# Heads' projection four heads to the 128 partitions with their stacks placed by transfers, and attention three units behind with four buffers

**Profile.** The page is one execution under the profiler, slowest core; times in us unless marked ns, Lnnn a source line. Parts: engine busy times, 40 slices in busy tenths (PEclk is TensorE's granted clock), DMA queues, the critical chain, the costliest instruction groups (busy, mean ns, idle before and its releaser), DMA issues. The chain is left out here.

```text
span 7402.9 us, 197261 instructions
## 1 busy us (share of the span) xinstructions
PE 4432.8 (60%) x57729; PEld 2954.3 (40%) x57760; DVE 6068.5 (82%) x39228; ACT 3312.4 (45%) x19034; POOL 267.4 (4%) x519
## 2 busy tenths in 40 slices
PE   4555555555555555555555555555459677887799
PEld 3444444444444444444444444444334322433344
DVE  8888888888888888888888888888676888887544
ACT  4444444444444444444444444444310135777333
POOL 0000000000000000000000000000000310000111
PEclk6555555555555555555555555555569888999899
DMA  1000000000000000000000000000018100000000
GB/s 47 15 15 15 15 14 15 15 15 15 15 15 15 15 15 14 15 15 15 15 15 15 15 15 15 15 14 6 2 68 288 38 0 2 1 1 1 25 4 6
DMA packets 87613, 161.05 MB, mean 22 GB/s; under 512 B 7415, under 2 KB 17567, under 8 KB 86561
## 3 DMA queue, kind: packets, MB, share of 16 engines
q1 hardware_dynamic: 86561, 148.83, 6.4%
HBM read 146.71 MB, written 2.10 MB: 20 GB/s over the span
## 5 line engine op out<-in xcount | busy, mean ns | idle before, releaser
L491 PE MATMUL lstm_gates<-lstm_h_parts,lstm_wrec 128*128 128x1 f16 x36864 | 1791.5, 168 | 2506.6 <-DVE lstm_h_parts L650 2494.6
L491 PEld LDWEIGHTS lstm_gates<-lstm_h_parts,lstm_wrec 128*128 128x128 f16 x36864 | 1448.3, 107 | 3114.3 <-DVE lstm_h_parts L650 3094.1
L549 ACT ACTIVATE lstm_tanhs<-lstm_gates 128x3 f32<-128x3 f32 x4096 | 716.8, 175 | 2450.1 <-PE lstm_gates L491 2449.6
L491 PE MATMUL lstm_gate_o<-lstm_h_parts,lstm_wrec 128*128 128x1 f16 x12288 | 1254.9, 165 | 0.0
L673 DVE RECIPROCAL lstm_rec<-lstm_dist 128x52 f32<-128x52 f32 (+1 forms) x2560 | 1175.8, 463 | 3.0 <-issue 0.8
L640 DVE TENSOR_TENSOR_SCAN lstm_sums<-lstm_tanhs 128x3 f32<-128x3 f32 x4096 | 702.7, 172 | 536.6 <-ACT lstm_tanhs L549 447.6
L491 PEld LDWEIGHTS lstm_gate_o<-lstm_h_parts,lstm_wrec 128*128 128x128 f16 x12288 | 961.1, 104 | 0.0
L559 ACT ACTIVATE lstm_both_tanh<-lstm_sums 128x1 f32<-128x1 f32 x4096 | 639.1, 156 | 418.5 <-DVE lstm_sums L640 7.2
L514 PE MATMUL lstm_acc<-msg,lstm_wt 128*128 128x128 f32 x2048 | 780.3, 488 | 37.9 <-DVE lstm_wt L681 37.9
L645 DVE TENSOR_SCALAR lstm_guard<-lstm_sums_again 128x1 int32<-128x1 int32 x4096 | 628.6, 153 | 141.4
L554 ACT ACTIVATE lstm_tanh_o<-lstm_gate_o 128x1 f32<-128x1 f32 x4096 | 701.3, 171 | 5.2 <-issue 5.2
(11 more groups left out here) (269 smaller groups left out, 5915.1 us busy)
## 6 DMA issues: line engine op xcount, KB each, us to landing
lstm_ring<-in_adj SPq DMA_DIRECT2D x256, 256.0 KB, 2.7
gnn_ring<-in_adj SPq DMA_DIRECT2D x64, 1024.0 KB, 5.3
w<-in_w SPq DMA_DIRECT2D x2, 1364.0 KB, 8.6
heads_cos<-in_cos SPq DMA_DIRECT2D x32, 64.0 KB, 2.0
heads_sin<-in_sin SPq DMA_DIRECT2D x32, 64.0 KB, 1.9
out<-x SPq DMA_DIRECT2D x8, 256.0 KB, 2.3
w<-in_w SPq DMA_DIRECT2D x2, 512.0 KB
wqk<-in_wqk SPq DMA_DIRECT2D x1, 768.0 KB, 4.0
```

The source lines that it names most:

```text
L491: return nc.tensor.matmul(o, wrec[:, w, g, :], h_parts[:, (n - 1) % NH, k:k + 1], start=False, stop=True, skip_group_check=True)
L549: nc.scalar.activation(tanhs_of_gates, gates[t % 2][:, i, :], ACT.Tanh, scale=unscale).then_inc(tanhs_ready, 1)
```

**Starting point.**

- median of three runs: 7408.36 us (7408.21 to 7410.67)
- the profiled execution's own time: 7404.67 us
- its span in the profile: 7402.9 us
- heads: GpSimd's first and last addition start: 5831.8 and 5946.0 us
- attend: VectorE's first and last low part start: 6249.8 and 6820.9 us
- 5850 to 5950 us (heads): PE, DVE, ACT, POOL busy: 76.56, 97.29, 29.49, 68.32 us
- 6600 to 6700 us (attend): PE, DVE, ACT busy: 85.32, 84.81, 84.00 us

**Task.**

```python
x = x + gnn(layernorm(x), adj)                 # layer 0
x = x + lstm_and_sums(layernorm(x)[None])[0]
x = x + gnn2(layernorm(x), adj)                # layer 1
x = x + ffn(layernorm(x)[None])[0]

def ffn(x):                                    # T=4096, C=128, NH=4, NKV=2, HD=32
    h = rmsnorm(x, ln1_w)
    q = (h @ wq.T).reshape(1, T, NH, HD).transpose(0, 2, 1, 3)
    k = (h @ wk.T).reshape(1, T, NKV, HD).transpose(0, 2, 1, 3)
    v = (h @ wv.T).reshape(1, T, NKV, HD).transpose(0, 2, 1, 3)
    q = q * cos + rotate_half(q) * sin
    k = k * cos + rotate_half(k) * sin
    scores = einsum('bhtd,bhsd->bhts', q, repeat(k, 2)) / sqrt(HD)
    att = softmax(where(causal, scores, -1e30))
    x = x + einsum('bhts,bhsd->bhtd', att, repeat(v, 2)) @ wo.T
    ...
```

**Modification.** In `heads` a unit is now all four query heads, or both key heads twice over, in one product: 16 units in place of 48. High and low parts are made for all 128 partitions in tiles of their own, and the rows of the stacks are placed from there by transfers from SBUF to SBUF of 32 rows each: the high rows of q and all of d_parts on SyncE's queue, the low rows of q and all of k on ScalarE's. Tables come in one transfer each, tiled four times in memory. In `attend` SKEW is 3, and the tiles of high and low parts are four instead of two. The diff, cut:

```diff
-SKEW = 2
+SKEW = 3
...
-    NQK = NHEAD + NKV
     NB = 4
+    NPAIR = NG // 2
     with Phase(nc, "heads") as ph:
         wv = ph.sb("wv", [P, NKV * HD])
         cos = [ph.sb(f"cos{i}", [P, G]) for i in range(2)]
         sin = [ph.sb(f"sin{i}", [P, G]) for i in range(2)]
         rs = [ph.sb(f"rs{i}", [P, G]) for i in range(2)]
         q = [ph.sb(f"q{i}", [P, G]) for i in range(NB)]
-        kept_keys = [ph.sb(f"kept_keys{kv}", [P, G]) for kv in range(NKV)]
-        dif = [ph.sb(f"dif{kv}", [3 * HD, G]) for kv in range(NKV)]
+        kept_keys = [ph.sb(f"kept_keys{i}", [P, G]) for i in range(2)]
+        high = [ph.sb(f"high{i}", [P, G], F16) for i in range(NB)]
+        low = [ph.sb(f"low{i}", [P, G], F16) for i in range(NB)]
+        dif = ph.sb("dif", [NKV * HD, G])
+        dif_high = [ph.sb(f"dif_high{i}", [NKV * HD, G], F16) for i in range(2)]
+        dif_low = [ph.sb(f"dif_low{i}", [NKV * HD, G], F16) for i in range(2)]
         plain = [ph.ps(f"plain{i}", [P, G]) for i in range(2)]
         turned = [ph.ps(f"turned{i}", [P, G]) for i in range(2)]
         vp = [ph.ps(f"vp{i}", [P, TPG, NKV * HD]) for i in range(2)]
@@ -906,13 +909,13 @@
         projected, turned_by, q_ready = ph.sem("projected"), ph.sem("turned_by"), ph.sem("q_ready")
         high_ready, low_ready = ph.sem("high_ready"), ph.sem("low_ready")
         dif_ready, dif_high_ready, dif_low_ready = ph.sem("dif_ready"), ph.sem("dif_high_ready"), ph.sem("dif_low_ready")
+        placed = [ph.sem(f"placed{i}") for i in range(NB)]
+        dif_placed = [ph.sem(f"dif_placed{i}") for i in range(2)]
         v_ready, v_stored, ones_ready = ph.sem("v_ready"), ph.sem("v_stored"), ph.sem("ones_ready")
         block = ph.block()
-        units = [(g, h) for g in range(NG) for h in range(NQK)]
-
-        def stack(n):
-            h = units[n][1]
-            return T.q_parts[h] if h < NHEAD else T.k_parts[h - NHEAD]
+        units = [(g, k) for g in range(NG) for k in range(2)]
+        copies = (16 * 3 * NHEAD, 16 * 3 * NKV)
+        blocks = [slice(i * HD, (i + 1) * HD) for i in range(NHEAD)]
...
+        def slot_free(eng, n):
+
+            if n >= NB:
+                eng.wait_ge(placed[n % NB], copies[units[n][1]] * (n // NB))
 
         @block.sync
         def _(sp):
             sp.dma_start(wv[:, :], T.D["wv"]).then_inc(loaded, 16)
-            for g in range(NG):
-                if g >= 2:
-                    sp.wait_ge(turned_by, NQK * (g - 1))
-                for quad in range(4):
-                    rows = slice(quad * HD, (quad + 1) * HD)
-                    sp.dma_start(cos[g % 2][rows, :], T.D["cos"][:, g * G:(g + 1) * G]).then_inc(tables[g % 2], 16)
-                    sp.dma_start(sin[g % 2][rows, :], T.D["sin"][:, g * G:(g + 1) * G]).then_inc(tables[g % 2], 16)
+
+            def load_tables(g):
+                sp.dma_start(cos[g % 2][:, :], T.D["cos"][:, g * G:(g + 1) * G]).then_inc(tables[g % 2], 16)
+                sp.dma_start(sin[g % 2][:, :], T.D["sin"][:, g * G:(g + 1) * G]).then_inc(tables[g % 2], 16)
+
+            def place_dif(n):
+                if not ends_pair(n):
+                    return
+                i, c = pair(n) % 2, slice(pair(n) * G, (pair(n) + 1) * G)
+                sp.wait_ge(dif_low_ready, pair(n) + 1)
+                for kv in range(NKV):
+                    for to, part in ((0, dif_high), (1, dif_low), (2, dif_high)):
+                        sp.dma_start(T.d_parts[kv][blocks[to], c], part[i][blocks[kv], :]).then_inc(dif_placed[i], 16)
+
+            load_tables(0)
+            load_tables(1)
+            for n, (g, k) in enumerate(units):
+                if k == 0:
+                    sp.wait_ge(high_ready, n + 1)
+                    for h in range(NHEAD):
+                        for to in (0, 1):
+                            sp.dma_start(T.q_parts[h][blocks[to], cols(n)],
+                                         high[n % NB][blocks[h], :]).then_inc(placed[n % NB], 16)
+                elif g + 2 < NG:
+                    sp.wait_ge(turned_by, n + 1)
+                    load_tables(g + 2)
+                place_dif(n - 3)
+            for n in range(len(units) - 3, len(units)):
+                place_dif(n)
+            for i in range(NB):
+                sp.wait_ge(placed[i], copies[i % 2] * (len(units) // NB))
+            for i in range(2):
+                sp.wait_ge(dif_placed[i], copies[1] * (NPAIR // 2))
...
-                nc.tensor.matmul(plain[n % 2][:, :], T.wqk[:, h, 0, :], x, start=True, stop=True)
-                nc.tensor.matmul(turned[n % 2][:, :], T.wqk[:, h, 1, :], x, start=True, stop=True).then_inc(projected, 1)
-                if h == NQK - 1:
+                nc.tensor.matmul(plain[n % 2][:, :], T.wqk[:, k, 0, :], x, start=True, stop=True)
+                nc.tensor.matmul(turned[n % 2][:, :], T.wqk[:, k, 1, :], x, start=True, stop=True).then_inc(projected, 1)
...
-            def low(m):
-
-                rows = low_rows(m)
+            def low_of(m):
+
                 dve.wait_ge(high_ready, m + 1)
-                nc.vector.tensor_tensor(stack(m)[rows, cols(m)], values(m)[rows, :], stack(m)[rows, cols(m)],
+                slot_free(dve, m)
+                nc.vector.tensor_tensor(low[m % NB][:, :], values(m)[:, :], high[m % NB][:, :],
                                         ALU.subtract).then_inc(low_ready, 1)
                 if ends_pair(m):
-                    kv = units[m][1] - NHEAD
-                    if pair(m) >= NKV:
-                        dve.wait_ge(dif_low_ready, pair(m) - NKV + 1)
-                    nc.vector.tensor_tensor(dif[kv][:, :], kept_keys[kv][0:3 * HD, :], values(m)[0:3 * HD, :],
+                    if pair(m) >= 1:
+                        dve.wait_ge(dif_low_ready, pair(m))
+                    nc.vector.tensor_tensor(dif[:, :], kept_keys[pair(m) % 2][0:NKV * HD, :], values(m)[0:NKV * HD, :],
                                             ALU.subtract).then_inc(dif_ready, 1)
 
             def low_of_dif(m):
                 if ends_pair(m):
-                    kv = units[m][1] - NHEAD
-                    d = T.d_parts[kv][HD:2 * HD, pair_cols(m)]
+                    i = pair(m) % 2
                     dve.wait_ge(dif_high_ready, pair(m) + 1)
-                    nc.vector.tensor_tensor(d, dif[kv][HD:2 * HD, :], d, ALU.subtract).then_inc(dif_low_ready, 1)
-
-            for n, (g, h) in enumerate(units):
+                    if pair(m) >= 2:
+                        dve.wait_ge(dif_placed[i], copies[1] * (pair(m) // 2))
+                    nc.vector.tensor_tensor(dif_low[i][:, :], dif[:, :], dif_high[i][:, :],
+                                            ALU.subtract).then_inc(dif_low_ready, 1)
+
+            for n, (g, k) in enumerate(units):
                 b = n % 2
-                if h == 0:
-                    dve.wait_ge(tables[g % 2], (g // 2 + 1) * 8 * 16)
+                if k == 0:
+                    dve.wait_ge(tables[g % 2], (g // 2 + 1) * 2 * 16)
                 dve.wait_ge(projected, n + 1)
                 if n >= 2:
                     dve.wait_ge(q_ready, n - 1)
                 if n >= NB:
                     dve.wait_ge(low_ready, n - NB + 1)
+                if k == 1 and g >= 4 and g % 2 == 0:
+                    dve.wait_ge(dif_ready, g // 2 - 1)
                 if ends_pair(n - NB):
                     dve.wait_ge(dif_ready, pair(n - NB) + 1)
-                if h >= NHEAD and g % 2 == 0 and g >= 2:
-                    dve.wait_ge(dif_ready, pair(n) - NKV + 1)
                 nc.vector.tensor_tensor(values(n)[:, :], plain[b][:, :], cos[g % 2][:, :], ALU.mult)
                 nc.vector.tensor_tensor(rs[b][:, :], turned[b][:, :], sin[g % 2][:, :], ALU.mult).then_inc(turned_by, 1)
                 if n >= 2:
-                    low(n - 2)
-                low_of_dif(n - 4)
+                    low_of(n - 2)
+                low_of_dif(n - 3)
...
+            def place(m):
+
+                if not 0 <= m < len(units):
+                    return
+                b = m % NB
+                act.wait_ge(low_ready, m + 1)
+                if units[m][1] == 0:
+                    for h in range(NHEAD):
+                        act.dma_start(T.q_parts[h][blocks[2], cols(m)], low[b][blocks[h], :]).then_inc(placed[b], 16)
+                else:
+                    for kv in range(NKV):
+                        for to, part in ((0, high), (1, low), (2, high)):
+                            act.dma_start(T.k_parts[kv][blocks[to], cols(m)],
+                                          part[b][blocks[kv], :]).then_inc(placed[b], 16)
+
             def high_of_dif(m):
                 if ends_pair(m):
-                    kv = units[m][1] - NHEAD
+                    i = pair(m) % 2
                     act.wait_ge(dif_ready, pair(m) + 1)
-                    nc.scalar.copy(T.d_parts[kv][0:3 * HD, pair_cols(m)], dif[kv][:, :]).then_inc(dif_high_ready, 1)
-
-            for n, (g, h) in enumerate(units):
```

(99 more changed lines are left out.)

**Predicted.** The prediction took VectorE as the bound of heads, then ScalarE's issue queue, and in attention a ring of waits with no engine full. Savings of 62 (heads), 40 (attention) and 2 us (graph product) took 7408 to 7304 us, range 7268 to 7345.

**Outcome.** Faster: a run takes 1.7% less time than it did.

The changed kernel took 7281.64 us (7278.91 to 7283.71, 4 runs), the kernel before 7409.35 us in the same comparison (7408.21 to 7410.67); the ratio is 0.9827, 95% interval 0.981 to 0.9844, or 127.7 us less. The profiled execution of after has a span of 7280.6 us, 122.3 us less than before's 7402.9 us.

What follows compares the result with a forecast made beforehand.

Steps and rivals of the forecast that it cites:

- both mechanisms: In heads, issuing transfers on ScalarE's queue replaces VectorE as bound; in attention, engines wait in a ring that the change lengthens.
- its term: Attention: four buffers and a skew of 3 were taken to save 40 us.
- theirs: Heads: 16 units in place of 48 were to save 62 us, the stage going from about 130 to about 68 us.
- the attention's ring: Attention: exponentials wait for scores queued behind a product awaiting a low part; three units, four after the change; 40 us saved.
- the floor under the 571 us: Attention: VectorE's total work, about 500 of the 570 us, was said to limit the gain.
- ScalarE's queue of issues: Heads: new bound, about 6.6 us for each of eight groups of 512 rows, 53 us in all.
- The forecast of 68 us: Heads after the change: ScalarE's 53 us, and with fill, landing and the last transfers about 68 us.
- the price of an issue: Heads: SyncE's issues follow each other at 0.46 us; ScalarE's were supposed to cost the same, ten per group, 4.6 us.
- The smaller weight transfer: Graph product: a smaller transfer of weights was to save 2 us.
- The way to end slower: 184 transfers at about 1.2 us make heads' queues need 150 us, attention gains nothing, held by two PSUM buffers: 7430 us; slower 0.03.

**Why the prediction was right, and where its terms were off.**

The forecast was 7304 us with a range of 7268 to 7345; measured were 7281.64 us. The direction, the range and both mechanisms held, but the attention gave 47 us more than its term and the heads 21 us less than theirs. That the sum ends 22 us off is in part luck: the two errors have opposite signs, and the attention's alone, 7304 - 47 = 7257 us, would have left the range.

**The main cause is the attention's ring.** Of the 127.7 us less, 82.9 us are the attention's: with its old form put back under the new projection the kernel took 7364.6 us. The prediction held that ScalarE's exponentials wait for scores which in TensorE's program order stand behind a product waiting for a low part; that was right. Before, TensorE waited 70.8 us for low parts, ScalarE 95.0 us for scores and VectorE 66.8 us for exponentials. After, TensorE waits 3.5 us for low parts, ScalarE 53.7 us for scores, VectorE 6.3 us for exponentials, and VectorE is busy 97.55 of 100 us. Distance and tiles need each other. With four tiles but products two units behind, and the old turns, the attention lasts 556.4 us, 14.7 us less than the 571.1 of before; with the larger distance but two tiles it lasts 668.5 us and the whole kernel is slower than before (7463.7 us). With both but the output projections at their old turns it lasts 507.8 us, with all three 484.1 us. TensorE's granted clock is not what carries it: from 6300 to 6700 us it was 0.93 to 0.98 before and in the form with four tiles alone, and 0.97 to 0.98 in the form that lasts 507.8 us. With the new turns it is 1.00; how much of the last 23.7 us that gives, no run separates.

**The attention's gain was taken too small: 40 us predicted, 87 us in the trace.** The step that failed is the size. VectorE's total of about 500 us was named as the floor under the 571 us, and then a little over half of the room was taken for no reason that a row gave. The ring itself, with the projections at their old turns, gave 63.3 us; the other 23.7 came with the moved turns. The stage even went below 500 us. In the trace of after VectorE's instructions that follow each other overlap: a low part starts at 6600.12 and lasts 1.23 us, the next VectorE instruction starts at 6601.26, 0.09 us before its end. So the sum of their lengths lies above the shortest time of the stage.

**The moved output projections were not in the sum at all.** The diff moves them from units 3, 5, 7, 9 to 5, 7, 9, 11. With everything else new, putting them back costs 23.7 us in the attention and 19.3 us in the whole time: TensorE's wait for the copied heads goes from 8.7 to 33.1 us, on average 3 us more in each of eight waits, because at unit 3 the projection follows at once on the last product of the step before. At the old distance and the old turns that wait was 19.8 us; what the new turns would do there was not run.

**Heads gave 41 us, not 62.** That VectorE's 48 units were the bound (97.29 of 100 us busy), and that ScalarE's queue of issues takes its place, was right. The forecast of 68 us was 53 us for ScalarE's part and 15 us for the fill, the landing and the last transfers. Measured are 89.7 us (first load issued at 5828.6 us to the first product of maxima at 5918.3 us), 72 us for ScalarE's part and 18 for the rest. Of the 19 us by which ScalarE's part is longer, an estimated 14 are the price of an issue: it was taken from loads of tables, 0.46 us apart, but transfers of 32 rows from SBUF to SBUF are 0.64 us apart. Ten of them per group on ScalarE's queue make 80 x 0.18 = 14 us. Their bytes do not count: with half the bytes in all 168 placing transfers the stage, from its first multiplication by a table, kept 78.6 of 81.0 us. With 32 issues fewer on SyncE's queue it fell to 74.9 us and not by the full 20, as ScalarE's copies and issues, 66 us from first to last, hold it. No run had fewer issues on ScalarE's own queue; that this queue closes the stage is read from the traces, in which SyncE stands idle for 5.6 us near the end until ScalarE's last issues and the copy behind them are done. The Trainium skill, Perfetto Trace Analysis, DMA Optimizations, says that where the generation of descriptors is the bottleneck, balancing transfers over the engines that can issue them may help; no run here moved transfers from one queue to the other; taking 32 of them off SyncE's alone gave 6.1 us.

The rest of the miss goes with queues that issue in order and hold up others. Waits of after from 5830 to 5920 us (what waited, for what, us in total, times, longest):

```profile
ACT heads_dif_high L1074 <- issue: 16.6, 4, 6.1
DVE heads_q L1036 <- DMA heads_sin<-in_sin: 15.4, 4, 5.7
PE heads_vp L993 <- ACT v L1050: 15.4, 5, 4.7
```

The loads of the tables stand behind eight or more issues on SyncE's queue, and VectorE waited 15.4 us for them, 8.5 us with 32 issues fewer on that queue; ScalarE's copies stand behind its own issues, 16.6 us before the high part of the differences alone, and TensorE waited for its copies of v. These waits overlap and were not taken apart by a run. TensorE's granted clock in this stage, 1.00 from 5840 to 5900 us before, was 0.76 to 0.83 after, where TensorE is busy 41.4 us of the 60 (48.9 before); what that costs was not separated either.

**The smaller weight transfer saved nothing.** 2 us were predicted in the graph product; from its first to its last product it took 234.1 us before and 234.9 us after.

**The way to end slower did not come.** It supposed 1.2 us for each of 184 small transfers, a count that has 16 loads of tables in it, and no gain in the attention. The median issue is 0.59 us on SyncE and 0.61 us on ScalarE, and the two score buffers did not hold the attention, as VectorE's 97.55 busy us in 100 show.

**What to carry to other kernels.**

Where several engines at 80 to 85% wait for each other in turn, look for the ring through one engine's program order, and enlarge its distance and its buffers together: one without the other gave 15 us here or cost 97 us, both together gave 63 us, and 87 us with the side work moved as well. Side work that waits for the end of a step has to move when the distance grows. When wide instructions are replaced by many small transfers, price an issue by a transfer of the same kind, multiply by the count per queue, and keep loads and copies that others wait for out of the line behind them.

**What the hardware showed that was not expected.**

An issue of a transfer of 32 rows of 1 KB from SBUF to SBUF took 0.59 to 0.61 us at the median and up to 1.7 us, against 0.42 us for a load of 32 rows of 2 KB from memory; halving the bytes left it at 0.59 us. The length goes with what was issued just before: in after a load of a table (128 rows of 2 KB) took 0.43 us behind another load (5829.94 us) and 0.58 to 0.61 us right behind transfers from SBUF to SBUF (5845.99, 5852.42 and 5858.79 us), and the load that followed it 0.43 us again.

In heads, VectorE instructions that read two tensors in SBUF took 0.68 us or up to 1.75 us. The one that makes the differences, in after:

```profile
L1011 DVE TENSOR_TENSOR heads_dif<-heads_kept_keys,heads_q x4: 676/1748/1753, 5853.7 to 5902.0; 64x512 f32<-64x512 f32 x4
```

The three long ones started while a GpSimd addition ran (one at 5887.56 us, beside an addition from 5887.12 us on that lasted 1.64 us; it ended 0.55 us after the addition did), and the last, at 5901.98 us, after GpSimd's last addition had ended at 5900.7 us, took 0.68 us. The Trainium skill, SBUF — State Buffer, in its section on the two separate sides of SBUF, says that a VectorE instruction with two SBUF inputs and a GpSimd instruction that reads SBUF exclude each other for the whole instruction; these durations agree.
